# Applying the layer weights to the node features first, and loading the turned probabilities as TensorE's weights

### Which function is being tuned?

```python
# layer 0
Wh = h @ W
src, dst = Wh @ a[:F_OUT], Wh @ a[F_OUT:]
e = jax.nn.leaky_relu(src[:, :, None] + dst[:, None, :], 0.2)
attention = jax.nn.softmax(jnp.where(adj > 0, e, NEG_INF), axis=-1)
h_prime = jnp.einsum('bij,bjf->bif', attention, Wh) + h @ W_res
# then elu, layernorm, gamma, beta
...
# layer 2, H = 4 heads
v = jnp.einsum('bnd,hdo->bhno', x, Wv) + bv[None, :, None, :]
q = jnp.einsum('bnd,hdo->bhno', x, Wq) + bq[None, :, None, :]
k = jnp.einsum('bnd,hdo->bhno', x, Wk) + bk[None, :, None, :]
scores = jax.nn.leaky_relu(jnp.einsum('bhno,bhmo->bhnm', q, k) / dk, 0.2)
prop = jax.nn.softmax(scores + mask[:, None, :, :], axis=-1)
feats = jnp.einsum('bhnm,bhmo->bhno', prop, v)
return jax.nn.leaky_relu(jnp.mean(feats, axis=1), 0.2)
```

### What was edited?

The products `x @ W` (layer 0) and `x @ Wv` (layer 2, four heads) are made once for all nodes and kept in SBUF: head 0's and layer 0's in `first_values`, the other three heads' in `value_bufs`, during steps 3 to 10 of layer 2. The product of a tile then has a turned 128 x 128 block of probabilities as weights and 64 columns of these values moving; its result is rows of 64 outputs in one PSUM bank, which `mix` reads. The fold, `copy_product` and `folded_in` are gone, `product` takes one tile and not half a pair, and the finishing steps beside the rows begin two steps earlier.

```diff
-        feats = sb("feats", [P, N])
+
+        value_bufs = sb("value_bufs", [P, 3, T, D])
+        values = value_bufs[:, 0]
+        feats = value_bufs[:, 1:3].rearrange("p h t d -> p (h t d)")
...
-        folded_in = sb("folded_in", [P, 8 * P])
+        first_values = sb("first_values", [P, T, D])
...
-        head_w = sb("head_w", [P, HEADS], F32R)
+
+        head_w = sb("head_w", [P, HEADS + C], F32R)
...
+        head_values = [first_values[:, :, :]] + [value_bufs[:, k] for k in range(HEADS - 1)]
...
-        OWN_WIDTH = {NODES: D + 2, LINE: D + 2, ATTEND: HEADS}
+        OWN_WIDTH = {NODES: D + 2, LINE: D + 2, ATTEND: HEADS + D}
...
+                dve.tensor_tensor(head_bias[:, tiles, :], own[:, :, 0:HEADS],
+                                  head_const[:].unsqueeze(1).to_broadcast([P, GROUP, HEADS]), ALU.add)
+                dve.tensor_copy(first_values[:, tiles, :], own[:, :, HEADS:]).then_inc(prep_own[layer], 1)
...
+        def first_values_tensor(pe, g):
+            at = await_bank(pe, row_of[NODES], ("values", g))
+            if g == 0:
+
+                pe.wait_ge(prep_wide[NODES], G)
+                pe.wait_ge(kept_landed, 16)
+            half = row_half(g)
+            for t in range(GROUP):
+                cols = slice((g * GROUP + t) * P, (g * GROUP + t + 1) * P)
+                mm = pe.matmul(at[:, t * D:(t + 1) * D], feats[half, cols], w0_sb[half, 0:D], start=True, stop=True)
+            mm.then_inc(first_made, 1)
+
+        def first_values_vector(dve, g):
+            dve.wait_ge(first_made, g + 1)
+            at = bank(row_of[NODES].at["values", g])
+            dve.tensor_copy(first_values[:, group_tiles(g), :],
+                            at[:, 0:GROUP * D].rearrange("p (t d) -> p t d", t=GROUP)).then_inc(first_out, 1)
...
+        def rest_values_tensor(pe, q):
+
+            at = await_bank(pe, row_of[ATTEND], ("rest", q))
+            width = (HEADS - 1) * D
+            for t in range(2):
+                cols = slice((2 * q + t) * P, (2 * q + t + 1) * P)
+                place, weights = at[:, t * width:(t + 1) * width], head_w[:, HEADS + D:]
+                pe.matmul(place, feat_high[:, cols], weights, start=True, stop=False)
+                mm = pe.matmul(place, feat_low[:, cols], weights, start=False, stop=True)
+            mm.then_inc(rest_made, 1)
+
+        def rest_values_scalar(act, q):
+            act.wait_ge(rest_made, q + 1)
+            at = bank(row_of[ATTEND].at["rest", q])[:, 0:2 * (HEADS - 1) * D]
+            act.activation(value_bufs[:, :, 2 * q:2 * q + 2, :], at.rearrange("p (t h d) -> p h t d", t=2, h=HEADS - 1),
+                           ACT.Copy).then_inc(rest_out, 1)
 
         def split_query(dve, src, head, slot, g):
             return dve.scalar_tensor_tensor(query[low_rows, slot, group_cols(g)], src[low_rows],
...
+        REST_AT = range(3, 3 + T // 2)
...
-                    if self.folds_at(n) is not None:
-                        order.append((("fold", self.folds_at(n)), ("weighed", self.folds_at(n) + 1)))
+                    if self.heads and n in REST_AT:
+                        order.append((("rest", n - REST_AT[0]), ("rest", n - REST_AT[0] + 1)))
...
-            def product(p, js):
-                pairs = [r.evac[n, c] for n in (2 * p, 2 * p + 1) for c in range(js[-1] // GROUP + 1)]
-                for by_act, evacuated in ((False, s.evac_dve), (True, s.evac_act)):
-                    counts = [count for by, count in pairs if by == by_act]
+            def product(m):
+                evacuated = [r.evac[m, c] for c in range(r.chunks)]
+                for by_act, out in ((False, s.evac_dve), (True, s.evac_act)):
+                    counts = [count for by, count in evacuated if by == by_act]
                     if counts:
-                        pe.wait_ge(evacuated, max(counts))
-                if layer == NODES and p == 0:
-                    pe.wait_ge(x_landed, 16)
-                if js[0] == 0 and p > 0:
-                    pe.wait_ge(s.prod_out, p)
-                for j in js:
-                    half = j % 2 * D
-                    mm = pe.matmul(ps[half:half + D, O0:O0 + 2 * P], nodes[layer][:, j, :], turned[:, p % 2, j, :],
-                                   start=(j < 2), stop=(j >= T - 2))
-                if js[-1] == T - 1:
-                    mm.then_inc(s.product, 1)
-            def fold(g):
-                start, size = r.groups[g]
-                pe.wait_ge(s.prod_out, (start + size) // 2)
-                at = await_bank(pe, r, ("fold", g))
-                head = r.head(start)
-                weights = wv_sb[:, head * D:(head + 1) * D] if heads else w0_sb[:, 0:D]
-                for u in range(size):
-                    mm = pe.matmul(at[:, u * D:(u + 1) * D], folded_in[:, u * P:(u + 1) * P], weights,
-                                   start=True, stop=True)
-                mm.then_inc(s.folded, 1)
+                        pe.wait_ge(out, max(counts))
+                if m == 0:
+                    pe.wait_ge(*((prep_own[ATTEND], G) if heads else (first_out, G)))
+                elif m == T:
+                    pe.wait_ge(rest_out, T // 2)
+                g = r.group_of(m)
+                start, _ = r.groups[g]
+                if m == start and g > 0:
+                    pe.wait_ge(s.weighed, g)
+                at = ps[:, O0 + (m - start) * D:O0 + (m - start + 1) * D]
+                source = head_values[r.head(m)]
+                for j in range(T):
+                    mm = pe.matmul(at, turned[:, m // 2 % 2, j, m % 2 * P:(m % 2 + 1) * P], source[:, j, :],
+                                   start=(j == 0), stop=(j == T - 1))
+                mm.then_inc(s.product, 1)
...
+                for g in range(G):
+                    first_values_tensor(pe, g)
...
-                if r.folds_at(n) is not None:
-                    fold(r.folds_at(n))
-                if n == T - 4 and not heads:
-                    product(n // 2 - 1, range(0, T // 2))
-                    product(n // 2 - 1, range(T // 2, T))
-                elif n >= 2 and (n != T - 3 or heads):
-                    product(n // 2 - 1, range(0, T // 2) if n % 2 == 0 else range(T // 2, T))
+                if heads and n in REST_AT:
+                    rest_values_tensor(pe, n - REST_AT[0])
+                if n == 2:
+                    product(0)
+                if n >= 2:
+                    product(n - 1)
                 if layer == NODES and 1 <= n <= HEADS:
...
-            for half in range(2):
-                product(r.steps // 2 - 1, range(half * T // 2, (half + 1) * T // 2))
-            fold(len(r.groups) - 1)
+            product(r.steps - 1)
...
-                if n % 2 == 0 and p >= 2:
-                    act.wait_ge(s.product, p - 1)
+                if n >= 4:
+                    act.wait_ge(s.product, n - 3)
...
-            def copy_product(p):
-                act.wait_ge(s.product, p + 1)
-                before = r.groups_to(2 * p)
-                k = p - r.groups[before][0] // 2
-                if p > 0 and k == 0:
-                    act.wait_ge(s.folded, before)
-                act.activation(folded_in[:, 2 * k * P:2 * (k + 1) * P], ps[:, O0:O0 + 2 * P],
-                               ACT.Copy).then_inc(s.prod_out, 1)
...
-                if heads and n == r.steps - 1:
-                    copy_product(n // 2 - 1)
+                if heads and n in REST_AT:
+                    rest_values_scalar(act, n - REST_AT[0])
...
-                dve.wait_ge(s.folded, g + 1)
+                dve.wait_ge(s.product, start + size)
                 dve.wait_ge(s.sums, g + 1)
                 if g > 0:
                     dve.wait_ge(s.added, g)
                 dve.scalar_tensor_tensor(part[:, 0:size, :],
-                                         bank(r.at["fold", g])[:, 0:size * D].rearrange("p (t d) -> p t d", t=size), weight,
+                                         ps[:, O0:O0 + size * D].rearrange("p (t d) -> p t d", t=size), weight,
                                          inv[:, tiles].unsqueeze(2).to_broadcast([P, size, D]),
                                          ALU.mult, ALU.mult).then_inc(s.weighed, 1)
```

More of the change, by code:

```diff
@@ L92, in build @@
         mixed = sb("mixed", [P, T, D])
-        values = sb("values", [P, T, D])
         tmp_a = sb("tmp_a", [P, T, D])
@@ L141, in build @@
         scaled = probs[:, 2, 0:N]
-        inverse = [folded_in[:, :], mixed[:, :, :].rearrange("p t d -> p (t d)")]
+        inverse = [first_values[:, :, :].rearrange("p t d -> p (t d)"), mixed[:, :, :].rearrange("p t d -> p (t d)")]
         upper_sb = tmp_a[:, :, :].rearrange("p t d -> p (t d)")[0:D, 0:upper_width]
@@ L284, in mix_weights_scalar @@
                            scale=-SHRINK * scale)
+            act.activation(head_w[:, HEADS:], wv_sb[:, 0:C], ACT.Copy)
             act.wait_ge(mix_even, 1)
-            act.activation(head_w[:], wv_sb[:, C:C + HEADS], ACT.Copy).then_inc(mix_copied, 1)
```

(67 more changed lines are left out.)

### What does the profiler show before the change?

The page is one execution under the profiler, slowest core; times in us unless marked ns, Lnnn a source line. Parts: engine busy times, 40 slices in busy tenths (PEclk is TensorE's granted clock), DMA queues, the critical chain, the costliest instruction groups (busy, mean ns, idle before and its releaser), DMA issues.

```text
span 695.3 us, 11566 instructions; the slowest of 8 cores (690.5 to 695.3 us)
## 1 busy us (share of the span) xinstructions
PE 633.7 (91%) x4590; PEld 438.5 (63%) x4590; DVE 557.8 (80%) x1000; ACT 572.7 (82%) x618; POOL 15.9 (2%) x29
## 2 busy tenths in 40 slices
PE   4598788788989999999999999999999999879995
PEld 3575566433467777777777777777777777423332
DVE  1897897898678888888787878887887886699995
ACT  2999995889759887887897878878887873999994
POOL 3300000000000000000000000000000000000000
PEclk9999999899999999999999999999999999999999
DMA  8996000000000000000000000000000000000001
GB/s 172 83 86 53 0 2 1 1 0 1 1 1 1 1 1 1 1 1 1 1 1 1 1 1 1 1 1 1 2 1 1 1 1 1 1 1 1 0 1 31
DMA packets 5141, 8.05 MB, mean 12 GB/s; under 512 B 2464, under 2 KB 2464, under 8 KB 4960
## 3 DMA queue, kind: packets, MB, share of 16 engines
q0 software_dynamic: 2304, 4.20, 7.4%
q1 hardware_dynamic: 2640, 2.66, 1.5%
q10 hardware_dynamic: 144, 0.46, 0.2%
HBM read 19.38 MB, written 0.52 MB: 29 GB/s over the span
## 4 chain that ended last, share of the span: by engine, by line
PE 56%; ACT 10%; DVE 5%; issue 3%; DVEq 0%; ACTq 0%
PE ps L912 17%; PE ps L895 17%; PE ps L875 8%; PE ps L876 8%; ACT probs L1295 3%; ACT probs L1298 3%; ACT probs_t L1302 2%; PE ps L925 2%; PE ps L1246 2%; PE ps L347 1%; DVE folded_in L1409 1%; DVE probs_t L1393 1%; ACT probs L980 1%; DVE mixed L1409 1%; PE ps L332 0%
## 5 line engine op out<-in xcount | busy, mean ns | idle before, releaser
L1098 DVE COPY turned<-ps 128x512 f32<-128x512 f32 x224 | 147.1, 687 | 59.2 <-PE ps L895 58.2
L912 PE MATMUL ps<-turned,node_bufs 128*64 128x256 f32 x1280 | 155.9, 386 | 1.1 <-ACT folded_in L1013 1.1
L912 PEld LDWEIGHTS ps<-turned,node_bufs 128*64 128x64 f32 x1280 | 86.3, 137 | 50.5 <-issue 15.2
L875 PE MATMUL ps<-feat_high,query 128*128 128x512 f32 x256 | 106.1, 414 | 0.7 <-DVE query L492 0.3
L876 PE MATMUL ps<-feat_low,query 128*128 128x512 f32 x256 | 100.5, 393 | 0.0
L895 PE MATMUL ps<-ident,probs_t 128*128 128x128 f32 x688 | 90.1, 276 | 4.0 <-ACT probs_t L995 4.0
L895 PE MATMUL ps<-ident,probs 128*128 128x128 f32 x592 | 79.8, 282 | 14.4 <-ACT probs L995 12.6
L895 PEld LDWEIGHTS ps<-ident,probs_t 128*128 128x128 f32 x688 | 76.4, 141 | 24.2 <-ACT probs_t L995 10.4
L1003 ACT ACTIVATE turned<-ps 128x512 f32<-128x512 f32 x96 | 56.0, 609 | 41.9 <-PE ps L895 41.9
L895 PEld LDWEIGHTS ps<-ident,probs 128*128 128x128 f32 x592 | 67.5, 144 | 32.1 <-issue 13.4
L995 ACT ACTIVATE probs_t<-probs_t 128x2048 f32<-128x2048 f32 x43 | 86.4, 2010 | 0.9
(11 more groups left out here) (181 smaller groups left out, 838.3 us busy)
## 6 DMA issues: line engine op xcount, KB each, us to landing
mask<-in_adj POOLq DMA_DIRECT2D x16, 256.0 KB, 24.9
feats<-in_x_turned SPq DMA_DIRECT2D x1, 1024.0 KB, 10.9
node_bufs<-in_x SPq DMA_DIRECT2D x1, 512.0 KB, 13.9
out<-tmp_a SPq DMA_DIRECT2D x4, 128.0 KB, 2.1
kept_sb<-in_kept ACTq DMA_DIRECT2D x1, 454.0 KB, 5.1
tmp_a<-in_upper SPq DMA_DIRECT2D x1, 256.0 KB, 13.5
tmp_b<-in_lower SPq DMA_DIRECT2D x1, 161.0 KB, 6.6
tmp_b<-in_biases SPq DMA_DIRECT2D x1, 130.0 KB, 14.1
```

Source lines behind the costliest of these rows:

```text
L875: pe.matmul(ps[:, cols], own, feat_high[:, cols], start=True, stop=False)
L912: mm = pe.matmul(ps[half:half + D, O0:O0 + 2 * P], nodes[layer][:, j, :], turned[:, p % 2, j, :], start=(j < 2), stop=(j >= T - 2))
L1098: dve.tensor_copy(turned[:, p % 2, c * GROUP:(c + 1) * GROUP, n % 2 * P:(n % 2 + 1) * P], bank(r.at["turn", n, c]).rearrange("p (a b) -> p ...
```

### What were the times without the change?

| | |
|---|---|
| time, median of 3 | 698.82 us (697.23 to 699.49) |
| time of the profiled execution | 697.1 us |
| span of its slowest core | 695.3 us |
| spans of the 8 cores | 690.5 to 695.3 us |
| mean granted TensorE clock of the cores | 0.977 to 0.990 |
| TensorE matmul busy | 633.7 us (91%), 4590 records |
| TensorE weight loads busy | 438.5 us (63%), 4590 records |
| ScalarE busy | 572.7 us (82%) |
| VectorE busy | 557.8 us (80%) |

### Did it help?

New time over old: 1.1425, so slower.

The changed kernel takes 799.21 us (median of 5 runs, 798.47 to 841.82) where the kernel before, now with two runs more, takes 699.33; the ratio is 1.1425, 95% interval 1.1399 to 1.1452. The forecast was 807 us, range 780 to 832. The profiled execution took 798.47 us, with spans of 790.3 to 796.7 us on its cores at mean granted clocks of 0.978 to 0.987, so the clock is as it was. In the run of 841.82 us four of the cores had a lower granted clock (0.917 to 0.939); the ratio of two kernels leaves out runs in such a slow state.

A forecast was written before the change was run, and what follows sets the result against it. TensorE was taken to bound the attention layer: +100 us there, +6 in the first layer, some +6 for values, less 3 to 4 for shorter layer ends, sum +108. Predicted 807 us, range 780 to 832.

The forecast's parts named there:

- TensorE sets the pace of the attention layer, and the copies taken off ScalarE are off the path: Attention layer: TensorE's chain has no gap, 5.62 us per step; removing ScalarE's copies of products gains nothing.
- The price of the new product, read from the fold: Attention layer: 32 records per tile at 0.115 us, the fold's shape, so 3.68 us per tile, +1.80.
- The rival: Product: in long runs record time goes with moving columns, product near 1.8 us, kernel about 685 us; faster given 0.03.
- The sum for the attention layer, +100 us without the values: Attention layer: product +1.80 us less the fold's 0.24 makes +1.56 per step, over 64 steps +100 us.
- The first layer, +6 us: First layer, 16 steps: +1.56 us each roughly uses up TensorE's slack and a little over, leaving +6 us.
- Making the values, +6, and shorter layer ends, -3 to -4: Both layers: making values up front or beside adds some 6 us; shorter layer ends give back 3 to 4.

### Why was the prediction right?

**The main cause.** The kernel went from 699.33 to 799.21 us because each tile's product now takes 32 TensorE records that each load 128x128 fp32 weights, at 0.110 us, where it took 16 records of 0.118 us, each with 256 columns, of two tiles, moving past 64 columns of weights: 3.52 for 1.88 us per tile, in a layer in which TensorE already worked without a gap. The price of such a record went with its weights and hardly with the columns moving past them. With the weights half as wide from the ninth tile of each layer on, and as many columns moving, a product took 2.01 us and the kernel 717.0; with half the moving columns instead, a product took 3.49 us at full clock, hardly less; with the product in fp32r, one record per block in place of two, 1.71 us. At full clock a record with 128x128 weights took 0.107 to 0.110 us from start to start (changed kernel, half the moving columns, fp32r); with 64 columns of weights and 64 moving it took 0.063. In the profile a load of the product lasts 192 to 194 ns on average in the changed kernel, with 128 columns, and 138 to 140 with 64. That the load sets the 0.110 us is inferred from these numbers, and no run shows whether it sets the 0.063.

**TensorE sets the pace of the attention layer, and the copies taken off ScalarE are off the path: right.** In that layer TensorE is busy 382.2 of 384.6 us before and 471.2 of 473.1 after. A step went from 5.62 to 7.12 us, the forecast was 7.2. ScalarE's busy time there fell from 312.2 to 305.4 us, and nothing came of it.

**The price of the new product, read from the fold: right in kind, a little too high.** The fold, which the change takes out, already had the new product's form, 128x128 weights and 64 moving columns. The prediction set 0.115 us per record between 0.120, the fold's busy time per record, and 0.110, the same with the tail taken out. The trace says 0.110. The chain of the kernel before would have given it at once; it has a whole fold, from start to start:

```profile
411.74 1.73 PE ps L925 x16
413.48 1.88 PE ps L912 x16
```

1.73 / 16 is 0.108 us. A burst of 16 already ran at the price of a long run. The rival was that in a long run a record's time goes with its moving columns, so that the kernel would take about 685 us. It is refuted: the long run takes 0.110 us per record with 64 columns moving and 0.109 with 32.

**The sum for the attention layer, +100 us without the values: 17 us too high.** Measured are +88.5 us with the values in it; the layer is 5.4 us shorter without them, which leaves +83.1. Per step the chains give +1.64 for the product, where +1.80 was forecast; the fold gave back 1.73 / 8 = 0.22; and the first twelve transposes behind a product gave back 0.14, which the forecast did not have. That is +1.28, times 64 = +82 us; 1 us of the layer is not accounted for. The mis-sized term is the record, 0.115 for 0.110: 32 x 64 x 0.005 = 10 us. The missing term is the transposes: 64 x 0.14 = 9 us.

**The first layer, +6 us: too low, measured +15.5.** The failed step is that TensorE's idle time would take up nearly all of the added work. The added work itself was about right: 16 steps x 1.56 = 25 us were forecast, and TensorE's busy time over the layer's products grew by 24.2 us (61.16 to 85.32). But the window that the forecast read, 4.5 of 25 us idle, makes 12.9 us over the layer's 71.2, which would have given +12; the +6 does not follow from it. Over all the products TensorE was idle 10.0 us and still is 1.4, so only 8.7 us were taken up: 24.2 - 8.7 = 15.5. Part of the 24.2 is the granted clock: it was 0.72 from 85 to 97 us where it had been 1.00, by estimate (1 - 0.72) x 12 = 3.4 us. And the pace changed its engine. Before, TensorE waited 9.4 us in this layer for probabilities from ScalarE; after, ScalarE waits 15.5 us for transposes from TensorE.

**Making the values, +6, and shorter layer ends, -3 to -4: about right.** Without making them the kernel took 794.97 us, 4.2 less, and its attention layer was 5.4 us shorter. From the last products to the end the changed kernel needs 108.8 for 110.5 us, since a copy of 0.39 us and a last fold of 1.10 us are gone from the chain; the line layer took 2.0 us less, whose cause was not looked for.

The two misses, 17 us too much in the attention layer and 9 to 10 too little in the first, partly cancel. That the total came within 8 us of 807 owes something to luck; either miss alone would have left a total of 790 or 817 us, still inside 780 to 832.

### What carries over to other kernels?

Before you swap the operands of a matmul, count loads and their columns, not multiplications. Here a record with 128x128 fp32 weights cost about 0.11 us at full clock with 32 or with 64 columns moving. A record with 64 columns of weights and 256 moving took 0.118 us and did twice the multiplications. So the small operand as weights and long runs of columns moving was the cheaper form, 1.88 us per tile beside 3.52. Look in the trace for an instruction that already has the new shape, and take its price from start to start in the chain of work. The copies and folds that the new orientation saved were worth only what they had cost on the engine that set the pace, 0.22 us of a step of 5.6.

### What did the runs show of the hardware that was not expected?

- The granted clock fell while TensorE stayed busy. With 32 of 64 columns moving, it stood at 0.50 from 85 to 130 us on the slowest core although TensorE was busy 45.0 of 45 us, and at 0.73 or 0.74 on the others. A product of 32 records took 6.69 us there, 0.209 per record, in place of 3.49 and 0.109 at a clock of 1.00. The fastest run took 850.48 us, 51 more than with twice the columns moving. In the changed kernel, too, the clock was 0.72 from 85 to 97 us with TensorE busy all the time. Why it falls stays open: halving the moving columns was the only change, and nothing was tried beyond it.
- The kernel with the fp32r product, half the records, also had a lower clock ahead of the attention layer (0.76 on average over the first layer's products, 0.99 in the kernel before). Its attention layer was 14 us shorter than the old one but began 14.5 us later, and the profiled run took 697.17 us, where the kernel before took 697.1.
- Behind the new product the first twelve transposes take 1.32 us, behind the old one 1.46. With the weights half as wide they take 1.46 again.
